# Perceiver layer: where the small steps behind cross-attention run for the first half of the tokens

## The diff under test

The chain of h = 0 moves earlier. a0, a1 and a2 run beside batch 6's second half and a3 behind its last value tiles; g runs in batch 7's value projection; b0 to b2 and c0 to c2 in batch 7's first half; c3 to d0 in its second half. Of h = 0 only the router d1 to d3 stays in the tail, between the first steps of h = 1. The filler behind steps is set anew (32 matmuls behind a3 of h = 1, none behind c0 to c6 of h = 0). a2, a3 and g of h = 0 use banks 1 and 0 instead of 1 and 2; the transposes `o` of batch 7's pass stand behind value tile 3 instead of tile 0 and wait for the GELU; a memset of `all1` moves to the start of the kernel.

```diff
--- before.py
+++ after.py
@@ -435,17 +435,24 @@
             return list(range(h * NT // 2, (h + 1) * NT // 2))
 
 
-        CHAIN_BESIDE = {5: "a0", 12: "a1"}
-        CHAIN_FIRST = {2: "a2", 4: "a3", UG - 1: "g"}
-        CHAIN_SECOND = {0: "b0", 4: "b1", 10: "b2"}
-        CHAIN_EARLY = [*CHAIN_BESIDE.values(), *CHAIN_FIRST.values(), *CHAIN_SECOND.values()]
-        CHAIN = [("c0", 0), ("a0", 1), ("c1", 0), ("a1", 1), ("c2", 0), ("a2", 1), ("c3", 0), ("a3", 1), ("c4", 0),
-                 ("g", 1), ("c5", 0), ("b0", 1), ("c6", 0), ("b1", 1), ("d0", 0), ("b2", 1), ("c0", 1), ("d1", 0),
-                 ("c1", 1), ("d2", 0), ("c2", 1), ("c3", 1), ("d3", 0), ("c4", 1), ("c5", 1), ("c6", 1), ("d0", 1),
-                 ("d1", 1), ("d2", 1), ("d3", 1)]
-
-        IDLE = {("c0", 0): 3, ("c1", 0): 4, ("c2", 0): 7, ("a2", 1): 3, ("a3", 1): 4, ("c5", 0): 2, ("c6", 0): 20,
-                ("c0", 1): 2, ("c1", 1): 3, ("c2", 1): 9, ("c5", 1): 2, ("c6", 1): 12, ("d1", 1): 2, ("d2", 1): 8}
+        CHAIN_BESIDE = {3: "a0", 7: "a1", 12: "a2"}
+        CHAIN_TURN = "a3"
+        CHAIN_VALUE = {1: "g"}
+        CHAIN_FIRST = {1: "b0", 3: "b1", 5: "b2", 8: "c0", 10: "c1", 12: "c2"}
+        CHAIN_SECOND = {0: "c3", 3: "c4", 6: "c5", 8: "c6", 11: "d0"}
+        CHAIN_EARLY = [*CHAIN_BESIDE.values(), CHAIN_TURN, *CHAIN_VALUE.values(), *CHAIN_FIRST.values(),
+                       *CHAIN_SECOND.values()]
+        CHAIN = [("a0", 1), ("d1", 0), ("a1", 1), ("d2", 0), ("a2", 1), ("a3", 1), ("d3", 0)] + [
+            (step, 1) for step in ("g", "b0", "b1", "b2", "c0", "c1", "c2", "c3", "c4", "c5", "c6", "d0", "d1", "d2", "d3")]
+
+        IDLE = {("d2", 0): 10, ("a2", 1): 3, ("a3", 1): 32, ("c0", 1): 3, ("c1", 1): 3, ("c2", 1): 14, ("c5", 1): 3,
+                ("c6", 1): 16, ("d1", 1): 3, ("d2", 1): 8}
+
+        def chain_banks(step, h):
+
+            if h == 0 and step in ("a2", "a3", "g"):
+                return bank[1], bank[0]
+            return bank[1 + 2 * h], bank[2 + 2 * h]
 
         def over_tiles(eng, step, start=None):
 
@@ -547,7 +554,6 @@
 
         def tail_pool(pool):
 
-            pool.memset(all1[:, :], 1.0).then_inc(s_route, 1)
             pool.wait_ge(l_rows, 16 * 7)
             pool.wait_ge(s_xn, NT)
             pool.tensor_tensor(x_sb[:, :, :], x_sb[:, :, :], rows[:, 6:7, :].broadcast_to([P, NT, D]), ALU.add
@@ -621,7 +627,7 @@
             return slice(h * T // 2, (h + 1) * T // 2)
 
         def chain_act(act, step, h):
-            bX, bY = bank[1 + 2 * h], bank[2 + 2 * h]
+            bX, bY = chain_banks(step, h)
             tt = slice(tiles_of(h)[0], tiles_of(h)[-1] + 1)
             if step in ("a2", "c0", "d1"):
 
@@ -677,13 +683,15 @@
         def chain_pe(pe, step, h):
 
 
-            bX, bY = bank[1 + 2 * h], bank[2 + 2 * h]
+            bX, bY = chain_banks(step, h)
             if step in ("a2", "c0", "d1"):
                 if step == "a2":
 
                     pe.wait_ge(s_route, 1)
                     if not h:
-                        pe.wait_ge(s_vcp, NB * NV)
+                        for k in range(KD):
+                            pe.wait_ge(s_ctxT[k], NB * NC)
+                        pe.wait_ge(s_mrow, 2 * (NB - 1))
                     for n in range(NT // 2):
                         pe.matmul(bY[:, n * D:(n + 1) * D], all1[0:1, :], rows[0:1, 2, :], start=(n == 0),
                                   stop=False, skip_group_check=True)
@@ -1028,11 +1036,13 @@
                     order.append(("k", c - 1))
             return order + [("k", NC - 1)] + [("k", NC + c) for c in range(NC)]
 
-        def value_order():
-
-            order, w = [("v", 0), ("o", 0)], 0
+        def value_order(last):
+
+            order, w = [("v", 0)] + [("o", 0)] * (not last), 0
             for t in range(1, KT):
                 order.append(("v", t))
+                if t == 3 and last:
+                    order.append(("o", 0))
                 if t > 1 and t % 2 == 0:
                     while w < min(UG, 4 + (t - 2) // 2 * 3):
                         order.append(("b", w))
@@ -1081,10 +1091,13 @@
 
         def batch_order(first, last=False):
             beside, half_ = [] if first else second_half(True), first_half(last)
+            value = value_order(last)
             if last:
                 beside = with_chain(beside, "s", {UG + n: step for n, step in CHAIN_BESIDE.items()})
+                beside = with_chain(beside, "a", {UB - 1: CHAIN_TURN})
+                value = with_chain(value, "v", CHAIN_VALUE)
                 half_ = with_chain(half_, "s", CHAIN_FIRST)
-            return beside + value_order() + half_
+            return beside + value + half_
 
 
         FIRST_ORDER = proj_order()
@@ -1194,6 +1207,7 @@
             pool.memset(half[:, :], -0.5).then_inc(s_half, 1)
             pool.memset(wqkT[:, :, :, :], 0.0).then_inc(s_wz, 1)
             pool.memset(bqk[:, :, :], 0.0).then_inc(s_wz, 1)
+            pool.memset(all1[:, :], 1.0).then_inc(s_route, 1)
             pool.memset(ident[:, :], 0.0).then_inc(s_const, 1)
             pool.memset(identb[:, :], 0.0).then_inc(s_const, 1)
             pool.wait_ge(s_const, 2)
@@ -1526,6 +1540,8 @@
 
                         pe.wait_ge(s_ocp, i)
                         pe.wait_ge(s_mrow, 2 * i)
+                        if i == NB - 1:
+                            pe.wait_ge(s_gelu, 1)
                         for blk in range(H // 8):
                             mm = pe.transpose(bank[0][:, blk * P:(blk + 1) * P], osb[:, blk * P:(blk + 1) * P],
                                               ident[:, :])
```

## The program it belongs to

```python
def xattn(Q, K):                       # 16 heads of 16
    Qp = Q @ Wq + bq; Kp = K @ Wk + bk; Vp = Kp @ Wv + bv
    attn = softmax(heads(Qp) @ heads(Kp).T / 4)
    O = layernorm(heads(Qp) + attn @ heads(Vp), g0, b0)
    return layernorm(O + gelu(O @ Wo + bo), g1, b1)

def attn(x):                           # per batch of 64 tokens, causal
    q = x @ w_q.T + b_q; k = x @ w_k.T + b_k
    return softmax(where(mask, q @ k.T / 4, -10000)) @ x

def ffn(x):                            # 8 experts, the best one per token
    logits = x @ Wr + br
    idx = argmax(logits); gate = softmax(logits)[idx]
    return gate * (gelu(x @ W1[idx] + b1[idx]) @ W2[idx] + b2[idx])

x = x + xattn(layernorm(x), ctx_1024)
x = x + attn(layernorm(x))
x = x + ffn(layernorm(x))
```

## The kernel as it stood

| | |
|---|---|
| median of 3 runs | 574.92 us (574.52 to 576.87) |
| profiled execution | 575.36 us, span 573.5 us |
| busy share of the span | TensorE 91%, VectorE 57%, ScalarE 52%, GpSimd 32% |
| mean granted TensorE clock | 0.965 |
| chain that ended last | TensorE 73%, VectorE 11%, ScalarE 4%, issue 4%, DMA 4% |
| line 744 (filler matmuls) in that chain, 395 to 515 us | 6.2% |
| end of attention (last value tiles copied out) | 448.75 us |
| first expert's hidden matmuls begin | 499.94 us |

### Its profile

The page is one execution under the profiler, slowest core; times in us unless marked ns, Lnnn a source line. Parts: engine busy times, 40 slices in busy tenths (PEclk is TensorE's granted clock), DMA queues, the critical chain, the costliest instruction groups (busy, mean ns, idle before and its releaser), DMA issues.

```text
span 573.5 us, 18173 instructions
## 1 busy us (share of the span) xinstructions
PE 520.5 (91%) x7326; PEld 383.9 (67%) x7326; DVE 324.8 (57%) x739; ACT 296.7 (52%) x573; POOL 181.5 (32%) x246
## 2 busy tenths in 40 slices
PE   1968999999999999989999999999997979799996
PEld 1646667776766767676677767667666534589995
DVE  6573774677378467627855773785747563711100
ACT  4422666575676657556665756756557412233331
POOL 6132423423342343325234233423451010141112
PEclk9978999999999999989999999999987996999999
DMA  8549766654765774475567547627795690049400
GB/s 259 159 162 274 228 207 194 204 163 141 218 200 165 183 224 147 150 221 151 171 190 225 160 132 223 173 88 221 208 345 192 232 355 1 10 148 387 175 7 13
DMA packets 67403, 104.75 MB, mean 183 GB/s; under 512 B 7332, under 2 KB 46165, under 8 KB 67332
## 3 DMA queue, kind: packets, MB, share of 16 engines
q1 hardware_dynamic: 53220, 88.98, 50.1%
q10 hardware_dynamic: 13296, 13.12, 7.6%
q0 software_dynamic: 816, 1.58, 0.8%
HBM read 78.12 MB, written 25.59 MB: 181 GB/s over the span
## 4 chain that ended last, share of the span: by engine, by line
PE 73%; DVE 11%; ACT 4%; issue 4%; DMA 4%; SPq 3%; POOL 0%; DVEq 0%; ACTq 0%; POOLq 0%
PE bank L1429 13%; PE bank L1521 10%; PE bank L1502 9%; PE bank L1471 8%; PE bank L1442 7%; PE bank L792 6%; PE bank L810 5%; PE bank L1405 4%; PE bank L1445 3%; DVE mx L1639 2%; ACT prob L1326 2%; SPq L1159 2%; DMA x_sb<-in_x 2%; DVE res L1626 1%; PE bank L744 1%
## 5 line engine op out<-in xcount | busy, mean ns | idle before, releaser
L1639 DVE TENSOR_REDUCE mx<-bank 128x1 f32<-128x512 f32 x192 | 122.0, 684 | 28.4 <-PE bank L1471 27.6
L1326 ACT ACTIVATE prob<-bank 128x512 f32<-128x512 f32 (+1 forms) x208 | 113.9, 596 | 38.5 <-PE bank L1502 36.1
L1224 POOL TENSOR_TENSOR kp<-res,kp 128x512 bf16<-128x512 f32 x64 | 59.9, 936 | 156.4 <-DVE kp L1633 155.4
L1247 POOL TENSOR_TENSOR vaug<-res 128x256 f32<-128x256 f32 (+1 forms) x104 | 74.9, 732 | 74.2 <-ACT res L1335 73.7
L1429 PE MATMUL bank<-cxT_part,wk_part 128*128 128x512 f32 (+1 forms) x384 | 94.5, 385 | 2.9 <-DVE res L1626 2.9
L1335 ACT ACTIVATE res<-bank 128x512 f32<-128x512 f32 (+1 forms) x104 | 62.2, 598 | 59.5 <-PE bank L1445 47.6
L1442 PE MATMUL bank<-wkv_parts,cxT_part 128*128 128x512 f32 (+1 forms) x208 | 83.6, 433 | 2.0 <-DVE qtok L1698 2.0
L1502 PE MATMUL bank<-qst,kst 114*128 114x64 bf16 (+1 forms) x1664 | 73.1, 196 | 9.3 <-ACT prob L1326 6.8
L1502 PEld LDWEIGHTS bank<-qst,kst 114*128 114x128 bf16 (+1 forms) x1664 | 60.2, 100 | 23.3 <-ACT prob L1326 10.5
L1429 PEld LDWEIGHTS bank<-cxT_part,wk_part 128*128 128x128 f32 x384 | 63.9, 193 | 15.9 <-DVE res L1626 3.4
L1521 PE MATMUL bank<-prob,vaug 128*17 128x64 f32 (+1 forms) x3328 | 69.8, 224 | 2.8 <-issue 2.3
(11 more groups left out here) (205 smaller groups left out, 529.1 us busy)
## 6 DMA issues: line engine op xcount, KB each, us to landing
kst<-k_parts SPq DMA_DIRECT2D x192, 200.1 KB, 4.0
w_sb<-in_L_ffn_W SPq DMA_DIRECT2D x18, 1024.0 KB, 11.2
cx<-in_ctx ACTq DMA_DIRECT2D x24, 512.0 KB, 4.6
k_parts<-kp SPq DMA_DIRECT2D x48, 256.0 KB, 3.5
k_parts<-kp SPq DMA_DIRECT2D x48, 144.2 KB, 3.3
qst<-q_parts SPq DMA_DIRECT2D x6, 256.0 KB, 4.2
a_slots<-empty SPq DMA_DIRECT2D x1, 1419.0 KB, 16.5
x_slots<-empty SPq DMA_DIRECT2D x1, 1408.0 KB, 15.1
```

The costliest lines, as they stand in the source:

```text
L1224: pool.tensor_tensor(kp[2][:, g, c * CH * P:c * CH * P + w], res[:, k % RR, 0:w], kp[1][:, g, c * CH * P:c * CH * P + w], ALU.subtract).th ...
L1247: pool.tensor_tensor(vaug[0:r, t, :, 0:DH], res[0:r, t % RR, 0:D].rearrange("p (h d) -> p h d", d=DH), res[0:r, t % RR, D:2 * D].rearrange ...
L1326: act.activation(prob[0:rows_, n % RP, :], bkS[n % 2][0:rows_, :], ACT.Exp).then_inc(s_exp, 1)
L1639: dve.tensor_reduce(mx[:, g * NPJ + j, c:c + 1], bkX(n)[:, :], AX.X, ALU.max).then_inc(s_mx, 1)
```

## On the chip

Change in run time: +2.1%.

| | before | changed |
|---|---|---|
| median | 575.89 us (574.52 to 578.55, 4 runs) | 587.02 us (585.05 to 591.43, 4 runs) |
| ratio | | 1.0212 (95% interval 1.0165 to 1.0259) |
| profiled execution, span | 575.36 us, 573.5 us | 585.05 us, 583.3 us |
| mean granted TensorE clock | 0.965 | 0.961 |

A forecast was written before the change was run, and what follows sets the result against it. TensorE sets the pace during attention, a chain of small dependent steps afterwards. Terms: 7.5 + 2.6 - 4.2 - 2 - 1.5 = 2.4 us saved, about 1 more if the clock recovers fully; predicted 571.5 us, range 566.5 to 577.5.

The forecast's parts named there:

- the price of VectorE's normalisations beside the maxima: Batch 7's first half: 6.4 us of normalisations beside the maxima, 0.41 us spare per pair, stall about 2 us.
- The strongest way to the other side: Normalisations delay maxima, TensorE idles, clock falls in batch 7 and tail; 2 us won, 6 more lost: 579 us.
- Saved in the tail: Tail without the first half's steps: 1.5 us from VectorE's steps plus 6 us from the second half's block, 7.5 saved.
- the small steps: Tail: VectorE's interleaved steps take 1.5 us less once the first half is gone.
- local attention block: Tail, second half, transposes to attention product: shrinks from some 14 us to 8, saving 6 us.
- 32 fillers would keep the clock up: Tail, second half's block: condition, with the first half's router product leaving, for the 6 us saving.
- Saved behind batch 7's first half: Exp table load of 1.28 us leaves there, and perhaps half of the clock's 2.7 us: 2.6 us saved.
- Given back: Moved block's matmuls join a full TensorE: q/k about 1.0, attention product 1.15, transposes and scores about 2; 4.2 us.
- The table load before the first exp: Table loads ahead of the first exp cost 1.5 us.

## Afterwards

### Why the prediction was wrong

The prediction was 571.5 us, a little faster, with 566.5 to 577.5 us as its range; the kernel took 587.02 us, 2.1% more than before.

**The main cause.** A normalisation step that the change moved into batch 7's first half needs a power from GpSimd, and GpSimd works through its list in order. In that list about seven us of preparations for the tail (an add to x_sb of 2.34 us, memsets, iotas, masks) stand ahead of the power. VectorE stood still for it for 4.2 us, after being held up beside the add; TensorE got no banks free and waited 5.8 us at one stroke, and its granted clock was 0.56 from 430 to 440 us, in and behind that wait. On one chip, where the kernel before took 576.91 us and nothing but this list was varied, the changed kernel took 580.71 us with the preparations at its start, 586.37 us as it is, and 594.37 us with some seven us of memsets added ahead of the power; the ratios to the kernel before are 1.0051, 1.0174 and 1.0269. So 5.7 of the 9.5 us that the changed kernel loses on that chip are this list (by the ratios 1.2 of 1.7%). Its order and its add both count: in the traces batch 7's first half took 27.0 us as changed, 23.3 us with only the two powers put ahead in the list, one before the add and one right behind it, so that the add still held up a small step of VectorE, and 20.6 us with the preparations gone from there. In the kernel before, the same preparations moved earlier changed nothing (1.0002, 0.9963 to 1.0041), because there GpSimd had been idle for 12.5 us when the power was asked for. The Trainium skill's page "TensorE: Matmul & The Clock Gate", in its section "Architectural detail", calls GpSimd's and VectorE's order strictly first in, first out. The traces agree: GpSimd ended its list at 429.0 us before it took the power, whose input was ready by 424.4 us, and VectorE took no maxima in the 4.2 us that it stood, though TensorE had written a pair by 426.4 us.

**The step that failed first** is the price of VectorE's normalisations beside the maxima, put at 2 us of stall. It summed VectorE's busy time against its slack and took every step's inputs as ready. With the list gone, TensorE's waits for maxima were 2.02 and 0.19 us: the size given for VectorE's own load was right, and the wait on a third engine was left out. The trace of the kernel before showed it: there GpSimd's list runs from 418.3 to 425.3 us and the normalisation starts at 435.7 us; moved to the start of the half, it asks for its power while GpSimd is at the head of that list. The strongest way to the other side, as the prediction put it, had the symptom (maxima held up, idle TensorE, a clock that falls) and even its 579 us were too low; it blamed the load and not the queue.

**How much hangs on which step.** The forecast's terms add up to 2.4 us saved, the traces show 9.8 us lost. Of these 12.2 us about 5 lie up to the end of batch 7's first half (6.2 us lost by the forecast's terms, 11.4 measured), 2 in its second half and 5 in the tail. With the list gone the first part lost 5.1 us, so there the forecast's other terms hold together. The tail is a second step that failed, as large in the forecast's miss as the first; it does not make the kernel slower than before.

**Saved in the tail: 7.5 us forecast, 2.4 us measured** (46.8 to 44.4 us). Without the first half's interleaved steps the small steps took 1.5 us less, as forecast, but the output projection, behind a fall of the clock at 470 us, took 3.68 us instead of 1.99, so that the part up to the second half's local attention took 21.2 us in both kernels. That local attention block did not shrink from 14 to 8 us: from its transposes to its product's add it took 12.1 us after 14.5, because its clock fell again at 484 us, as it had in the kernel before (1.97 us for its q/k product in both). The forecast that 32 fillers would keep the clock up was wrong. With 22 more fillers spread over the tail, and GpSimd's preparations at the kernel's start, the block took 9.2 us and the tail 40.2 us, 6.5 less than before, at full clock; so even then the block was not at 8. The time of that version is 0.9998 of before (0.9945 to 1.0050) against 1.0013 (0.9945 to 1.0082) without the added fillers, so in time this stays unproven.

**Saved behind batch 7's first half: 2.6 us forecast.** The exp table load did leave that place, but the clock did not come back with it (0.70 from 450 to 460 us, 0.73 before). The second half took 14.0 us instead of 13.3, with about 1.5 us of matmuls added in it, so about 0.8 us were won.

**Given back: 4.2 us of matmuls** were about right (0.5, 1.6 and 0.4 us in the first half, 1.5 in the second). Moving the output projection of the first half of the tokens beside batch 6 was counted as neutral. It cost 3.0 us there. With only the steps up to that projection and the GELU moved, and the normalisations and the local attention left where they were, batch 7's first half took 18.9 us, as before, so it did not give them back, and the kernel took 1.0052 of before (1.0011 to 1.0094). The table load before the first exp, 1.5 us in the forecast, is seen at 1.28 us, of which TensorE waited 0.71 us.

**What stays open.** With the queue gone the kernel still is not faster: 1.0051 (1.0008 to 1.0095) on one chip and 1.0013 (0.9945 to 1.0082) on another. Its trace wins 4.1 us in the tail and 0.5 us in batch 7's second half, and loses 3.0 us beside batch 6, 0.6 us in batch 7's values and 1.6 us in its first half. Whether the rest is the early output projection, VectorE's load or the clock behind both can't be told by these runs; their intervals overlap.

### What to carry to other kernels

Before a step is moved earlier, list every engine that it touches, the lightly loaded ones too, and read for each what stands ahead of it in that engine's own order and when that is done; a share of 32% busy says nothing about a list that is full just there. Put preparations that need no late input at the start of the kernel, away from any other engine's small steps. Where the bounding engine waits in a stretch, price the fall of its clock behind the wait too, and look for it again after the change.

### What the runs showed of the hardware

A large GpSimd add (x_sb, 2.34 us, two SBUF inputs) held up tiny VectorE operations beside it, which take 0.16 to 0.17 us elsewhere: a product of two SBUF inputs took 1.69 us with the first power put ahead of the add, such products took 2.29 and 2.24 us with the preparations moved ahead of batch 7's values in the changed kernel and in the kernel before, and in the changed kernel itself the variance step's follower started 2.40 us after it (recorded as 3.31 us). The maxima, which VectorE reads from PSUM, went through beside the same add in the kernel before (1.29 us for a pair, as elsewhere).

The Trainium skill says in "SBUF — State Buffer", Who interferes with whom, that a VectorE instruction with two SBUF inputs contends with a GpSimd instruction that reads SBUF, that whichever comes second blocks until the first is done, and that a reduce does not contend; the three products and the maxima agree. The variance step is a tensor_scalar with one SBUF input, which by the same section contends only in a mode that uses both ports. It was held up; whether it ran in that mode no trace shows.

TensorE's granted clock fell to its lower level (0.50 of full, 1.2 GHz) at 470 us in the changed kernel. From 462 to 470 us the engine was busy for 6.37 us and no single gap was longer than 0.91 us, so this fall came without a long wait. The same work does not always bring it: in the changed kernel with GpSimd's preparations at its start, the same stretch (457 to 465 us) has TensorE busy for 6.36 us with a longest gap of 0.92 us, and the clock stayed at 1.00 until behind 475 us. With fillers added it stayed at 1.00 from 460 to 490 us in the one trace there is. What decides between the two isn't shown.
